# A decoder block on one core: per-head states as 32x32 blocks, and a reordered start and end

### What does this kernel compute?

```python
# chunks of 128 rows; q, k, v = silu(x @ Wq), silu(x @ Wk), silu(x @ Wv)
scores = jnp.einsum('bchd,bshd->bhcs', qb, kb) * D[None]
o_intra = jnp.einsum('bhcs,bshd->bchd', scores, vb)
o_inter = jnp.einsum('bchd,bhde->bche', qb, S) * q_decay[None, :, :, None]
S_new = chunk_decay[None, :, None, None] * S + jnp.einsum('bshd,bshe->bhde', kb * k_decay[None, :, :, None], vb)
...
o = o * sigmoid(gate)          # gate = x @ Wg1 @ Wg2
og = o * rsqrt(mean(o * o over each head) + 1e-5) * norm_w
x = layernorm(x + og @ Wo)
# cross attention on the context (512 x 256 a sequence)
x = layernorm(x + x @ softmax((ctx @ Wq + bq) @ (ctx @ Wk + bk).T))
# gated feed-forward, 512 -> 1536 -> 512, weights rounded to float8_e4m3
x = layernorm(x + (silu(x @ gate_w * gate_scale) * (x @ up_w * up_scale)) @ down_w * down_scale)
```

### Which lines change?

The state tile shrinks from 128 to 32 columns a chunk, and four 32x32 matmuls on the diagonal replace each 128x128 one. VectorE no longer masks the state. In the opening, the loads of the first columns of Wq and Wk move to ScalarE's queue, the split of Wq comes behind all of x's, ScalarE makes the high parts of Wv, and VectorE half of its low parts. In the passage to phase 2 and in the last sequence stages are put in another order, and the squares for the column norms go from VectorE to ScalarE. The scaling of the down weights moves from before the feed-forward into its first 12 tiles, on VectorE. The last output tile is computed in two column halves, and VectorE does its residual addition. The first weight piece is prepared behind the first state.

```diff
-            state = s1("state", [P, C - 1, P])
+            state = s1("state", [P, C - 1, HD])
...
                     if c >= 1:
-                        mm = nc.tensor.matmul(bank[4][:, span], state[:, c - 1, :], qd[:, g % 2, c - 1, :],
-                                              start=False, stop=True, skip_group_check=True)
+                        for j in range(J):
+                            r = slice(j * HD, (j + 1) * HD)
+                            mm = nc.tensor.matmul(bank[4][r, span], state[r, c - 1, :], qd[r, g % 2, c - 1, :],
+                                                  start=False, stop=True, skip_group_check=True)
...
-                        nc.vector.tensor_tensor(
-                            state[:].rearrange("p c (j e) -> p c j e", j=J),
-                            bank[5][:, 0:(C - 1) * HD].rearrange("p (c e) -> p c e", c=C - 1).unsqueeze(2)
-                            .to_broadcast([P, C - 1, J, HD]),
-                            head_rows[:].unsqueeze(1).unsqueeze(3).to_broadcast([P, C - 1, J, HD]), ALU.mult
-                            ).then_inc(state_step, 1)
+                        nc.vector.tensor_copy(state[:, 0, :], bank[5][:, 0:HD]).then_inc(state_step, 1)
                         for c in range(1, C - 1):
                             dve.wait_ge(state_step, 2 * m + c)
                             nc.vector.scalar_tensor_tensor(
                                 out=state[:, c, :], in0=state[:, c - 1, :], scalar=qdec[:, g, P - 1:P],
-                                in1=state[:, c, :], op0=ALU.mult, op1=ALU.add
+                                in1=bank[5][:, c * HD:(c + 1) * HD], op0=ALU.mult, op1=ALU.add
...
                     st += [("q_decay",) + later, ("state", b, g)]
+                    if g == 0:
+                        st.append(("prep", b, 0))
...
-                        ("v", nb, 2), ("heads_back", b, g), ("ot", b, g), ("v", nb, 3), ("out", b, 0), ("prep", b, 8),
-                        ("out", b, 1), ("out", b, 2), ("prep", nb, 0), ("out", b, 3), ("end", b)]
+                        ("v", nb, 2), ("heads_back", b, g), ("ot", b, g), ("v", nb, 3), ("out", b, 0), ("stats", b, 0), ("prep", b, 8),
+                        ("out", b, 1), ("stats", b, 1), ("norm", b, 0), ("out", b, 2), ("stats", b, 2), ("norm", b, 1),
+                        ("out", b, 3), ("stats", b, 3), ("norm", b, 2), ("norm", b, 3)]
...
-                return [("setup", 0, 0), ("masks", 0, 0), ("masks", 0, 1), ("x", 0, 0), ("x", 0, 1), ("setup", 0, 1),
-                        ("x", 0, 2), ("x", 0, 3), ("setup", 0, 2), ("masks", 0, 2), ("masks", 0, 3), ("setup", 0, 3),
...
+                return [("setup", 0, 0), ("masks", 0, 0), ("masks", 0, 1), ("x", 0, 0), ("x", 0, 1), ("x", 0, 2),
+                        ("x", 0, 3), ("setup", 0, 1), ("setup", 0, 2), ("masks", 0, 2), ("masks", 0, 3), ("setup", 0, 3),
...
-                for w, dst, src in (("wq", wq_raw, wq), ("wk", wk_raw, wk)):
-                    sp.dma_start(dst[:, :, FIRST], src.rearrange("(k p) n -> p k n", p=P)[:, :, FIRST]
-                                  ).then_inc(wqk_loaded[w, "first"], 16)
+                sp.wait_ge(wqk_loaded["wk", "first"], 16)
                 sp.dma_start(wv_raw, wv.rearrange("(k p) n -> p k n", p=P)).then_inc(wv_loaded, 16)
...
+                        for w, dst, src in (("wq", wq_raw, wq), ("wk", wk_raw, wk)):
+                            act.dma_start(dst[:, :, FIRST], src.rearrange("(k p) n -> p k n", p=P)[:, :, FIRST]
+                                          ).then_inc(wqk_loaded[w, "first"], 16)
...
+                    if i == 0:
+                        nc.vector.tensor_scalar(wdn[:, f, :], wdn[:, f, :], back[:, f:f + 1], None, ALU.mult
+                                                ).then_inc(wdn_done, 1)
...
+                    if last_tile(i, t):
+                        dve.wait_ge(x2k_ready, n)
+                        for h, cols in enumerate(HALVES):
+                            dve.wait_ge(dn_ps, n + h)
+                            nc.vector.tensor_tensor(y3[:, t, cols], bank[4 + t % 2 + h][:, cols], down_b[:, cols], ALU.mult
+                                                    ).then_inc(dn_done, 1)
+                            dve.wait_ge(dn_done, 2 + n + h)
+                            nc.vector.tensor_tensor(y3[:, t, cols], y3[:, t, cols], x2k[:, t, cols], ALU.add
+                                                    ).then_inc(y3_ready, 1)
+                            dve.wait_ge(y3_ready, n + h)
+                            nc.vector.bn_stats(bst4[:, h, :], y3[:, t, cols])
```

More of the change, by code:

```diff
@@ L67 @@
 QKV_USES = C + 2 * G
+V_LO = K // 2
 def f32v(ap):
@@ L182, in build @@
             ident_zero, head_rows_step, wg1_zero = sem("ident_zero"), sem("head_rows_step"), sem("wg1_zero")
+            wv_lo_done = sem("wv_lo_done")
             x_loaded = [sem(f"x{t}_loaded") for t in range(C)]
@@ L248, in heads @@
                     if g == G - 1 and nb is None:
-                        return st + scores
+                        return st
                     q = [("q",) + later]
@@ L277, in outputs_and_values @@
                 return [("v", nb, 0), ("ss", b, g), ("g1", nb), ("wide", b, g), ("v", nb, 1), ("prep", b, 7),
-                        ("v", nb, 2), ("heads_back", b, g), ("ot", b, g), ("v", nb, 3), ("out", b, 0), ("prep", b, 8),
-                        ("out", b, 1), ("out", b, 2), ("prep", nb, 0), ("out", b, 3), ("end", b)]
+                        ("v", nb, 2), ("heads_back", b, g), ("ot", b, g), ("v", nb, 3), ("out", b, 0), ("stats", b, 0), ("prep", b, 8),
+                        ("out", b, 1), ("stats", b, 1), ("norm", b, 0), ("out", b, 2), ("stats", b, 2), ("norm", b, 1),
+                        ("out", b, 3), ("stats", b, 3), ("norm", b, 2), ("norm", b, 3)]
             def first_batch_start():
-                return [("setup", 0, 0), ("masks", 0, 0), ("masks", 0, 1), ("x", 0, 0), ("x", 0, 1), ("setup", 0, 1),
-                        ("x", 0, 2), ("x", 0, 3), ("setup", 0, 2), ("masks", 0, 2), ("masks", 0, 3), ("setup", 0, 3),
[3 rows of a table removed]
+                return [("setup", 0, 0), ("masks", 0, 0), ("masks", 0, 1), ("x", 0, 0), ("x", 0, 1), ("x", 0, 2),
+                        ("x", 0, 3), ("setup", 0, 1), ("setup", 0, 2), ("masks", 0, 2), ("masks", 0, 3), ("setup", 0, 3),
+                        ("q", 0, 0), ("k", 0, 0), ("setup", 0, 4), ("v", 0, 0), ("v", 0, 1), ("setup", 0, 5),
+                        ("k_turned", 0, 0), ("q_decay", 0, 0), ("v", 0, 2), ("v", 0, 3), ("g1", 0), ("wo", 0),
+                        ("tables", 0)]
             def last_batch():
@@ L296, in last_batch @@
                     ("X", "ctx")] + st[ctx:] + [
[L297 to L301, removed]
-                    ("X", "at", 2, 3), ("prep", b, 8),
-                    ("out", b, 0), ("X", "squares", 0), ("X", "xm", 0), ("out", b, 1), ("X", "squares", 1), ("X", "xm", 1),
-                    ("X", "squares", 2), ("X", "xm", 2), ("X", "squares", 3), ("X", "xm", 3), ("out", b, 2),
-                    ("X", "x2t", 0, 1), ("out", b, 3), ("X", "x2t", 2, 3), ("X", "norms"), ("end", b),
+                    ("X", "qk"), ("ss", b, g - 1), ("scores", b, g), ("probs", b, g), ("state", b, g), ("prep", b, 5),
+                    ("wide", b, g - 1), ("X", "en", 0, 1), ("heads_back", b, g - 1), ("values", b, g, 0),
+                    ("values", b, g, 1), ("X", "soft", 0, 1), ("ot", b, g - 1), ("values", b, g, 2), ("gate", b, g),
+                    ("values", b, g, 3), ("prep", b, 6), ("gated", b, g),
+                    ("X", "x1t", 0, 1), ("ss", b, g), ("X", "en", 2, 3), ("X", "soft", 2, 3), ("wide", b, g),
+                    ("prep", b, 7), ("X", "x1t", 2, 3), ("heads_back", b, g), ("ot", b, g), ("X", "at", 0, 1),
+                    ("X", "at", 2, 3), ("prep", b, 8),
+                    ("out", b, 0), ("stats", b, 0), ("X", "squares", 0), ("X", "xm", 0),
+                    ("out", b, 1), ("stats", b, 1), ("norm", b, 0), ("X", "squares", 1), ("X", "xm", 1),
+                    ("X", "squares", 2), ("X", "xm", 2), ("X", "squares", 3), ("X", "xm", 3),
+                    ("out", b, 2), ("stats", b, 2), ("norm", b, 1), ("X", "x2t", 0, 1),
+                    ("out", b, 3), ("X", "x2t", 2, 3), ("stats", b, 3), ("norm", b, 2), ("X", "norms"), ("norm", b, 3),
                     ("X", "scales")]
@@ L360, in build @@
             nmax, esum, einv = s2("nmax", [P, C]), s2("esum", [P, C]), s2("einv", [P, C])
-            bst2, bst3 = s2("bst2", [P, 6]), s2("bst3", [P, 6])
+            bst2, bst3, bst4 = s2("bst2", [P, 6]), s2("bst3", [P, 6]), s2("bst4", [P, 2, 6])
             mv2, mv3 = s2("mv2", [P, C, 2]), s2("mv3", [P, C, 2])
@@ L382, in build @@
             const2, norms_done = sem("const2"), sem("norms_done")
-            sq_pool, sq_act, sq_dve = sem("sq_pool"), sem("sq_act"), sem("sq_dve")
-            back_done = sem("back_done")
```

(94 more changed lines are left out.)

### What did one profiled run look like?

How to read it: one execution, slowest core, us unless ns; L and a number is a source line. 1 busy time by engine, 2 the same in 40 slices (tenths; PEclk the granted TensorE clock), 3 DMA queues, 4 the chain that set the end, 5 groups by cost and what they waited for, 6 DMA issues and landing times.

```text
span 702.6 us, 11714 instructions
## 1 busy us (share of the span) xinstructions
PE 658.6 (94%) x4377; PEld 433.8 (62%) x4388; DVE 402.5 (57%) x723; ACT 223.4 (32%) x438; POOL 319.0 (45%) x326
## 2 busy tenths in 40 slices
PE   4999998999989998997898999999999999999994
PEld 3767786777867786775684556545564455644442
DVE  4656727664566636566786755367553675545423
ACT  6233430334124420244535541135311353103310
POOL 1967545557346644554553323343233432326324
PEclk9999999999999999797899999999999999999998
DMA  6403213321113205321004002020010100001001
GB/s 217 131 29 106 77 31 105 90 75 45 60 53 112 74 15 151 80 87 30 16 31 165 1 5 57 16 75 0 15 45 15 45 0 0 0 15 45 1 1 60
DMA packets 29390, 38.18 MB, mean 54 GB/s; under 512 B 8880, under 2 KB 13232, under 8 KB 29360
## 3 DMA queue, kind: packets, MB, share of 16 engines
q1 hardware_dynamic: 28640, 37.77, 17.7%
q10 hardware_dynamic: 720, 0.01, 0.1%
HBM read 29.39 MB, written 8.39 MB: 54 GB/s over the span
## 4 chain that ended last, share of the span: by engine, by line
PE 79%; DVE 8%; POOL 4%; issue 3%; DMA 2%; ACT 2%; DVEq 0%; SPq 0%; POOLq 0%; ACTq 0%
PE bank L760 22%; PE bank L773 11%; PE bank L1283 11%; PE bank L681 10%; PE bank L1294 6%; PE bank L696 3%; PE bank L1253 3%; PE bank L1250 3%; PE bank L1358 2%; PE bank L1319 2%; PE bank L1386 2%; DVE probs L1485 1%; DMA wdn<-in_L_attn_Wq_dram 1%; DMA raw<-in_L_ffn_gate_w_dram 1%; PE bank L1303 1%
## 5 line engine op out<-in xcount | busy, mean ns | idle before, releaser
L760 PE MATMUL bank<-x2t_hi,wgu 128*128 128x512 f16 x384 | 145.7, 380 | 3.2 <-DVE fu L924 2.9
L760 PE MATMUL bank<-x2t_lo,wgu 128*128 128x512 f16 x384 | 145.5, 379 | 0.0
L570 POOL TENSOR_TENSOR fu_lo<-fu,fu_hi 128x512 f16<-128x512 f32 x48 | 55.7, 1161 | 135.9 <-ACT fu_hi L639 135.7
L1096 POOL TENSOR_TENSOR raw<-raw,magic 128x512 f32<-128x512 f32 x36 | 46.1, 1281 | 100.5 <-DVE magic L1464 100.5
L773 PE MATMUL bank<-wdn,fu_lo 128*128 128x512 bf16 x192 | 72.8, 379 | 0.6
L645 ACT ACTIVATE th<-bank,tanh_scale 128x512 f32<-128x512 f32 x48 | 32.9, 686 | 114.6 <-PE bank L760 114.6
L773 PE MATMUL bank<-wdn,fu_hi 128*128 128x512 bf16 x181 | 68.6, 379 | 0.0
L760 PEld LDWEIGHTS bank<-x2t_hi,wgu 128*128 128x128 f16 x384 | 37.5, 98 | 49.6 <-issue 4.5
L760 PEld LDWEIGHTS bank<-x2t_lo,wgu 128*128 128x128 f16 x384 | 37.6, 98 | 41.7
L919 DVE SCALAR_TENSOR_TENSOR tu<-th,bank 128x512 f32<-128x512 f32 x48 | 32.9, 685 | 37.4 <-ACT th L645 37.2
L1119 POOL TENSOR_TENSOR rs<-ss_e,neg_half 128x16 f32<-128x16 f32 x16 | 47.0, 2941 | 8.4 <-DVE ss_e L1519 8.4
(11 more groups left out here) (192 smaller groups left out, 1480.8 us busy)
## 6 DMA issues: line engine op xcount, KB each, us to landing
xy<-in_x_dram SPq DMA_DIRECT2D x32, 256.0 KB, 3.6
x_scratch<-xy SPq DMA_DIRECT2D x16, 256.0 KB, 3.2
x1n<-x_scratch SPq DMA_DIRECT2D x16, 256.0 KB, 2.7
out_dram<-y SPq DMA_DIRECT2D x16, 256.0 KB, 2.0
raw<-in_L_ffn_gate_w_dram SPq DMA_DIRECT2D x12, 256.0 KB, 2.9
raw<-in_L_ffn_up_w_dram SPq DMA_DIRECT2D x12, 256.0 KB, 2.7
raw<-in_L_ffn_down_w_dram SPq DMA_DIRECT2D x12, 256.0 KB, 2.6
cn<-in_ctx_dram SPq DMA_DIRECT2D x4, 512.0 KB, 4.4
```

Source lines behind the costliest of these rows:

```text
L570: nc.gpsimd.tensor_tensor(fu_lo[:, f, :], fu[:, f % 2, :], fu_hi[:, f, :], ALU.subtract).then_inc(flo_done, 1)
L760: mm = nc.tensor.matmul(bank[first_bank + f % 2][:], wgu[:, w, k, f * P:(f + 1) * P], xt[:, k, :], start=(k + q == 0), stop=(k == K - 1 an ...
L1096: nc.gpsimd.tensor_tensor(piece, piece, magic[:, r % 2, :], ALU.add).then_inc(raw_added, 1)
```

### How fast was the old version?

| | before |
|---|---|
| median of three runs | 700.56 us |
| the profiled execution | 704.36 us (span 702.6 us) |
| TensorE busy | 658.6 us (94%) |
| VectorE busy | 402.5 us (57%) |
| GpSimd busy | 319.0 us (45%) |
| ScalarE busy | 223.4 us (32%) |
| TensorE's share of the chain that ended last | 79% |
| VectorE's share of that chain | 8% |
| mean granted TensorE clock | 0.973 of full speed |

### What was predicted before the run?

The prediction took TensorE to bound the kernel in the linear-attention stage. Its terms of 7, 2.5, 1.5, 1.5 and 1 us summed to 13.5 us, from 700.6 to 687.1 us; it predicted 687 us, range 680 to 697.

### Did it help?

Run time went down by 3.3%.

The changed kernel takes 677.58 us (median of four runs, 677.48 to 680.24), the kernel before 701.49 us in the same comparison: a ratio of 0.967 with a 95% interval of 0.962 to 0.972, 23.9 us less. The profiled execution took 677.62 us, with a span of 675.9 us against 702.6.

A forecast was written before the change was run, and what follows sets the result against it.

The forecast's parts named there:

- The rest of the reordering I count as nothing: All reordering of stages beyond the opening, the down-weight scaling and the end: forecast to save nothing.
- The state products, 7 us: Linear attention, state times decayed queries: four 32x32 blocks replace each of 48 full products, saving 5.4 to 10.8 us, taken as 7.
- Ending the wait for the state, 2.5 us: VectorE's state work, unmasked and 32 columns wide, ends most of the value products' 3.3 us wait: 2.5 us.
- The opening, 1.5 us: Earlier first query and key columns, weight pieces no longer before the input's low parts, against a 4.3 us wait: 1.5 us.
- The scaling of the down weights, 1.5 us: Feed-forward: scaling the down weights inside the first inner tiles attacks the 2.9 us wait for fu: 1.5 us.
- The end, 1 us: Last output tile: the 1.27 us GpSimd addition becomes a half-width VectorE addition behind the last half tile: 1 us.
- The rival: The 192 small state products run serially, 1.07 us a set, 26 us more: about 720 us; slower by over 1%: 0.06.

### Why was the prediction too cautious?

The main cause of the 23.9 us is a piece of feed-forward weights, rounded on VectorE and GpSimd, that no longer stands between the last two output tiles of a sequence. With that move alone the kernel before went from 701.4 to 686.4 us, 15.0 us. The piece had held up the masking of the next sequence's scores by 2.6 us on VectorE and GpSimd; TensorE then idled 2.7 to 3.0 us in each of three passages (from the first score product of a sequence to that of its second head group), and its granted clock in the passages was 0.86 to 0.87 (part of each at 0.50, which is 1.2 instead of 2.4 GHz). With the move the passages took 24.2 instead of 36.0 us, at a granted clock of 1.00. Additions on VectorE that put the idle time back into the changed kernel, with all else as changed, made it 16.7 us slower; by the traces 9.1 us of idle time cost 15.3 us of span. The Trainium skill, "TensorE: Matmul & The Clock Gate", section "HAM oscillation — how this bites in real kernels", describes a kernel in which TensorE's waits bring its clock down, so that the work behind each of them starts at the low clock. The traces agree in part: the clock of the passages was 0.86 to 0.87 before and 1.00 without the idle time, but 0.89, 0.90 and 1.00 with it put back, so it does not fall behind each wait. Of the other 8.9 us, the traces put some 5.3 in the last sequence and 3.2 in the end.

- **"The rest of the reordering I count as nothing" is the step that failed.** The move of the weight piece, which falls under it, was worth 15.0 us by itself. The wait stood in the very row of the value products that the prediction drew on (6.1 us for the masked scores, about 2 us in each of three passages), but it never asked what kept VectorE there. That it still forecast a faster kernel was in good part luck: of its 13.5 us only the 1 us for the end was confirmed by the runs, and the main cause was none of its terms.
- **The state products, 7 us, are the second miss.** The busy time of a group, 25.6 us over 48 products, was read as the time that a product costs. It is not: matmuls overlap, and part of these ran at half clock. From start to start, where the clock was full, a full product took 0.42 us and a set of four small ones 0.35, by the timelines. The kernel before:

```profile
136.19 0.49 PE L1253 MATMUL bank<-qd,state 128*128 128x128 f32 x2
136.61 0.43 PE L1250 MATMUL bank<-probs,v 128*32 128x128 f32 x8
```

  And the kernel after:

```profile
129.81 0.42 PE L1284 MATMUL bank<-qd,state 32*32 32x128 f32 x8
130.16 0.42 PE L1279 MATMUL bank<-probs,v 128*32 128x128 f32 x8
```

  Even the 0.07 us did not arrive: from the first value product to the next group's first score product the group took 3.24 us (135.61 to 138.85) and takes 3.30 (129.23 to 132.53). With the small states alone the kernel took 700.97 us against 701.4 (a ratio of 0.9966 to 1.0016); with the old states put back into the changed kernel it was 0.6 us longer, with ranges that overlap. So the prediction's gain per product, 0.53 us less a set at 0.31 to 0.42 us, was too large from the start: from start to start it is 0.07 us, 3.4 us over the 48, and none of it was seen.
- **Ending the wait for the state, 2.5 us**: the mechanism was right (3.3 to 0.5 us with the small states alone), the gain was not: that kernel was no faster, and its three passages took 36.7 us instead of 36.0, at clocks of 0.76 to 0.81. With the weight piece moved and the old states kept, the wait fell to 1.1 us as well.
- **The opening, 1.5 us**: 1.0 between the two traces, and not shown to come from the change. The first transposes start at 4.07 instead of 4.83 us, but the wait behind them, which was to shrink, grew from 4.3 to 5.9 us, now for the split of Wq. The first score product came at 39.1 instead of 40.1 us; with the small states alone, and the opening as before, it came at 39.1 us too.
- **The scaling of the down weights, 1.5 us**: no gain is seen. The wait for fu, the input of the down product, did fall from 2.9 to 0.8 us, but phase 2 takes 324.3 instead of 323.9 us, with a new wait of 3.3 us for the context's load. The shorter wait itself is not shown to be the scaling's: with the small states alone and the scaling as before it was 1.2 us, and phase 2 took 323.9 us there too.
- **The end, 1 us**: 3.2, mis-sized. From the last matmul to the end of the span it was 9.1 us and is 5.9. Before, GpSimd first finished the rstd of the tile before (to 696.24 us, 2 us after the last tile's scaling on VectorE had ended) and only then began its 1.26 us addition; now VectorE scales and adds the last half tile at once, in 0.42 and 0.43 us, and of the last tile's steps only its normalization is still done in full width.
- **The clock was left out altogether.** By (1 - PEclk) times the stretch, PEclk being the granted clock, it took at most 1.7 + 1.7 + 1.6 us of the old passages and 10.4 us of the last sequence, against 1.6 us after: up to 13.8 of the 26.7 us between the two traces, half of the gain.
- **The rival**, small products that run one after another and a time of about 720 us, did not come true: a set of four takes 0.35 us instead of the 1.07 feared, as a set of four value products does (136.61 to 136.96 us before).

The last sequence gave 9.3 us between the two traces, and nearly all of it is clock: TensorE's idle time in it fell only from 7.7 to 6.5 us. Smaller stretches show where the clock fell. The kernel before (sums by stretch):

```profile
282.80:290.00 7.20, 7.20 (x50) 6.26 (x50) 3.54 (x8) 1.55 (x5) 4.99 (x3) 0.51 0.33 96
322.50:334.70 12.20, 9.76 (x43) 7.84 (x43) 7.05 (x13) 4.58 (x12) 3.75 (x2) 0.58 0.08 21
343.70:348.70 5.00, 4.89 (x14) 3.88 (x15) 2.96 (x8) 1.34 (x3) 3.91 (x5) 0.66 0.00 0
```

and the kernel after:

```profile
309.40:314.00 4.60, 4.60 (x21) 3.91 (x22) 2.83 (x6) 1.71 (x5) 4.00 (x3) 0.63 0.16 57
```

The first of the old stretches carries on the fall of the third passage and took at most 3.5 us. With the weight piece alone moved it is gone, and the last sequence, in its old order, takes 82.8 us: 4.0 of the 9.3 us go with the piece. The other two begin during or behind TensorE's waits of 2.43 us for og and 2.34 us for ot_lo, both made by VectorE, and took at most 5.1 and 1.7 us. In the new order the wait for og is 0.26 us and that for ot_lo is gone; one fall is left, behind a 2.17 us wait for osq, and took at most 1.7 us. That the new order of stages gives these other 5.3 us is argued from the traces: no run took it alone. It stayed at 77.5 and 76.8 us, both at a clock of 0.98, in the two other kernels that have it.

### What carries over to other kernels?

Before sizing a cheaper instruction, look for the short idle stretches of the engine that bounds the kernel, here TensorE, and ask what the engine that TensorE waits for was busy with: moving one side job out of the way of a passage was worth 15 us here, and products of a quarter of the columns nothing that could be measured. Where the granted clock falls behind such a stretch, idle time can cost more than itself (here 15.3 us of span for 9.1 us of idle time). Size a small matmul from the start of one to the start of the next at full clock, not by its group's busy time.

### What did the runs show of the hardware?

In the passages before, waits of 1.9 and 0.8 us with 0.4 us of work between them were followed by time at half clock (a granted clock of 0.50), while the longer 3.3 us wait for the context in the changed kernel was not: the granted clock of phase 2 there, and of the 8 us behind that wait, is 1.00. What nearly the same idle time costs in clock differs: the passages' mean was 0.86 to 0.87 before, 0.76 to 0.81 with the small states alone, and 1.00 in one passage of three with the idle time put back. The half clock can outlast its cause: behind the third passage of the kernel before, the next 7.2 us ran at a mean of 0.51 with TensorE busy throughout. Four float32 products on the diagonal 32x32 blocks, into one bank, took 0.35 us a set from start to start, no more than four 128x32 products, and less than one full 128x128 product with its 0.42 us. The Trainium skill, "TensorEngine Tiling (Array Packing)", section "Key Properties", says that different tiles can load weights and multiply in parallel; these times agree.
